# A fused attention and expert kernel: expert blocks written out, index copy and residual moved to GpSimd, row work of the first attention put in other slots

### What is the reference?

```python
# first attention: queries from x, keys and values from ctx (rotated keys) and from x
ln = layer_norm(latents);  xn = layer_norm(ctx)
q = (ln @ Wq);  k = concat(rope(xn @ Wk), ln @ Wk);  v = concat(xn @ Wv, ln @ Wv)   # 8 heads of 64
x = x + (softmax(q k^T / 8) @ v) @ Wo
# second part: x + ffn(layernorm(x)); within it an attention with 16 heads of 8, then experts
hn2 = layer_norm(h)                                  # 4096 rows
idx = argmax(hn2 @ gate_w + gate_b)                  # one of 8 experts for each row
y = relu(hn2 @ w1[idx] + b1[idx]) @ w2[idx] + b2[idx]
return x + h + y
```

### What does the change do?

In the first attention the row work is put in other slots: `ln_scale` and `ln_apply` from slot 1 to slot 0 of a group, `ln_apply` behind the first `normalise`; `ln_offset` ahead of the third `normalise`; the first `rope_add` behind the second `normalise`. DVE's `ln_stats` for a group moves from slot 1 to slot 3 of the group before. The loop has one iteration fewer, which is written out. In the expert stage the blocks are written out with no loop, ACT and DVE load one expert number for each block instead of two, and POOL, not DVE, copies the indices and adds the residual.

```diff
-            with eng.Fori(first, ITER - 1) as i:
+            with eng.Fori(first, ITER - 2) as i:
                 for j in range(UN):
                     slot(i, j)
-            for i in range(ITER - 1, ITER + 1):
+            for i in range(ITER - 2, ITER + 1):
...
-        def blocks_pipeline(eng, slot):
-
-            for n in range(-2, 4):
-                slot(n, n % 2)
-            with eng.Fori(2, (BLOCKS - 1) // 2) as i:
-                slot(2 * i, 0)
-                slot(2 * i + 1, 1)
-            for n in range(2 * ((BLOCKS - 1) // 2), BLOCKS + 4):
+        def blocks_pipeline(slot):
+
+            for n in range(-1, BLOCKS + 1):
                 slot(n, n % 2)
...
(SP)
-            with sp.Fori(1, BLOCKS // NR) as i:
-                for r in range(NR):
-                    load_rows(NR * i + r, r)
-            for n in range(NR * (BLOCKS // NR), BLOCKS):
+            for n in range(NR, BLOCKS):
                 load_rows(n, n % NR)
...
(POOL, first attention)
+                even, m, np_ = j % 2 == 0, 2 * (g + 1) + jj // 2, (j // GB + 1) % 2
+                if jj == 0 and valid(g + 2, GROUPS):
+                    ln_scale(g + 2, j // GB)
                 if jj == 2 and valid(g + 2, GROUPS):
                     ln_gain(g + 2, j // GB)
-                if j % 2 == 1 and valid(g + 1, GROUPS):
-                    rope_add(2 * (g + 1) + jj // 2, g + 1, (j // GB + 1) % 2, jj // 2)
+                    ln_offset(g + 2, j // GB)
+                if jj == 3 and valid(g + 1, GROUPS):
+                    rope_add(m, g + 1, np_, 1)
                 if valid(s, B):
                     normalise(s, j % 2)
-                if jj == 1 and valid(g + 2, GROUPS):
-                    ln_scale(g + 2, j // GB)
+                if jj == 0 and valid(g + 2, GROUPS):
                     ln_apply(g + 2, j // GB)
-                if jj == 2 and valid(g + 2, GROUPS):
-                    ln_offset(g + 2, j // GB)
+                if jj == 1 and valid(g + 1, GROUPS):
+                    rope_add(m, g + 1, np_, 0)
...
(POOL, experts)
+            def result_rows(n, q, r):
+
+                pool.wait_ge(hr_in[r], 16 * (n // NR + 1))
+                wait(pool, out_sent[q], 16 * (n // 2))
+                pool.tensor_copy(ids[q][:], hr[r][:, 2 * D:ROW]).then_inc(m_ids, 1)
+                pool.wait_ge(m_yb, n + 1)
+                pool.tensor_tensor(ys[q], yb[q], hr[r][:, D:2 * D], ALU.add).then_inc(m_y, 1)
+
             for n in range(BLOCKS):
+                result_rows(n, n % 2, n % NR)
...
(ACT)
+            of = {}
+
             def slot3(n, q):
                 if valid(n + 1, BLOCKS):
-                    e1 = expert(act, n + 1)
-                    w1_copy(n + 1, 1 - q, e1)
+                    of[n + 1] = expert(act, n + 1)
+                    w1_copy(n + 1, 1 - q, of[n + 1])
                 if valid(n, BLOCKS):
-                    e0 = expert(act, n)
-                    relu_half(n, q, e0)
-            blocks_pipeline(act, slot3)
+                    relu_half(n, q, of[n])
+            blocks_pipeline(slot3)
...
(DVE, first attention)
+            ln_stats(0, 0)
+
...
-                if jj == 1 and valid(g + 2, GROUPS):
-                    ln_stats(g + 2, par)
+                if jj == 3 and valid(g + 3, GROUPS):
+                    g_half[0] = i + 1 + par
+                    ln_stats(g + 3, (par + 1) % 2)
...
(DVE, experts)
-            def result(n, q, r, e):
+            def result(n, q, e):
                 dve.wait_ge(m_2_psum, n + 1)
                 wait(dve, m_y, n - 1)
                 dve.tensor_tensor(yb[q], bk[5 + q][:, 0:D], rowb[:, bass.ds(e * D + R_MB2 * D, D)],
                                   ALU.add).then_inc(m_yb, 1)
-                dve.wait_ge(m_yb, n + 1)
-                sent = n // 2 if isinstance(n, int) else n_half[0]
-                wait(dve, out_sent[q], 16 * sent)
-                dve.tensor_copy(ids[q][:], hr[r][:, 2 * D:ROW]).then_inc(m_ids, 1)
-                dve.tensor_tensor(ys[q], yb[q], hr[r][:, D:2 * D], ALU.add).then_inc(m_y, 1)
...
-                e1 = expert(dve, n) if valid(n, BLOCKS) else None
-                e2 = expert(dve, n - 1) if valid(n - 1, BLOCKS) else None
                 if valid(n + 1, BLOCKS):
-                    hT_copy(n + 1, (k + 1) % 2)
+                    hT_copy(n + 1, 1 - q)
                 if valid(n, BLOCKS):
-                    relu_half(n, k % 2, e1)
+                    relu_half(n, q, of[n])
                 if valid(n - 1, BLOCKS):
-                    result(n - 1, (k - 1) % 2, (k - 1) % NR, e2)
...
+                    result(n - 1, 1 - q, of[n - 1])
+                if n >= 0 and valid(n + 1, BLOCKS):
+                    of[n + 1] = expert(dve, n + 1)
```

More of the change, by code:

```diff
@@ L875, in residual @@
                 dve.tensor_tensor(xt, bO[:, 0:D], xt, ALU.add).then_inc(x1_done, 1)
+            ln_stats(0, 0)
             def slot(i, j):
                 s, g, jj, par = UN * i + j, 2 * i + j // GB, j % GB, j // GB
-                g_half[0] = i + 1
                 even = j % 2 == 0
@@ L1113, in result, with slot3 @@
                                   ALU.add).then_inc(m_yb, 1)
-                dve.wait_ge(m_yb, n + 1)
-                sent = n // 2 if isinstance(n, int) else n_half[0]
-                wait(dve, out_sent[q], 16 * sent)
-                dve.tensor_copy(ids[q][:], hr[r][:, 2 * D:ROW]).then_inc(m_ids, 1)
-                dve.tensor_tensor(ys[q], yb[q], hr[r][:, D:2 * D], ALU.add).then_inc(m_y, 1)
-            n_half = [None]
-            def slot3(n, k):
-                e1 = expert(dve, n) if valid(n, BLOCKS) else None
-                e2 = expert(dve, n - 1) if valid(n - 1, BLOCKS) else None
+            of = {0: expert(dve, 0)}
+            def slot3(n, q):
                 if valid(n + 1, BLOCKS):
-                    hT_copy(n + 1, (k + 1) % 2)
+                    hT_copy(n + 1, 1 - q)
                 if valid(n, BLOCKS):
-                    relu_half(n, k % 2, e1)
+                    relu_half(n, q, of[n])
                 if valid(n - 1, BLOCKS):
-                    result(n - 1, (k - 1) % 2, (k - 1) % NR, e2)
[L1133 to L1140, removed]
+                    result(n - 1, 1 - q, of[n - 1])
+                if n >= 0 and valid(n + 1, BLOCKS):
+                    of[n + 1] = expert(dve, n + 1)
+            blocks_pipeline(slot3)
         @block.tensor
@@ L1414, in rows_transpose @@
             def rows_transpose(n, r):
-                pe.wait_ge(hr_in[r], 16 * turn(n))
+                pe.wait_ge(hr_in[r], 16 * (n // NR + 1))
                 wait(pe, m_hT, n)
                 pe.transpose(bk[0][:, 0:P], hr[r][:, 0:D], ident).then_inc(m_hT_psum, 1)
-            def turn(n):
-                return n // NR + 1 if isinstance(n, int) else n_turn[0]
-            n_turn = [None]
             def layer1(n, q):
@@ L1442, in layer2, with slot3 @@
                 last.then_inc(m_2_psum, 1)
-            def slot3(n, k):
+            def slot3(n, q):
                 if valid(n + 1, BLOCKS):
-                    rows_transpose(n + 1, (k + 1) % NR)
+                    rows_transpose(n + 1, (n + 1) % NR)
                 if valid(n, BLOCKS):
-                    layer1(n, k % 2)
+                    layer1(n, q)
                 if valid(n - 1, BLOCKS):
[L1450 to L1460, removed]
+                    layer2(n - 1, 1 - q, expert(pe, n - 1))
+            blocks_pipeline(slot3)
 def kernel(x, ctx_1024, L0_xattn_gamma_x, L0_xattn_beta_x, L0_xattn_gamma_l, L0_xattn_beta_l, L0_xattn_Wq,
```

### What does the profiler show before the change?

The page is one execution under the profiler, slowest core; times in us unless marked ns, Lnnn a source line. Parts: engine busy times, 40 slices in busy tenths (PEclk is TensorE's granted clock), DMA queues, the critical chain, the costliest instruction groups (busy, mean ns, idle before and its releaser), DMA issues.

```text
span 677.3 us, 18188 instructions
## 1 busy us (share of the span) xinstructions
PE 584.1 (86%) x5605; PEld 453.8 (67%) x5606; DVE 415.9 (61%) x1163; ACT 381.4 (56%) x1114; POOL 420.5 (62%) x522
## 2 busy tenths in 40 slices
PE   2588999999999999999799999898998679888883
PEld 2367777777787777777545766666766548777772
DVE  0465666667766666666127878888988635555552
ACT  1256666666676676667516776575766415444440
POOL 5556767787667777784265767598996652333332
PEclk9979999999999999999999999899999969999997
DMA  4040655444445556990000000000000132222220
GB/s 171 18 154 17 264 165 161 129 135 127 120 145 163 163 163 179 289 276 12 1 0 2 1 4 2 9 18 33 18 33 26 57 102 71 69 67 60 65 59 8
DMA packets 46326, 60.27 MB, mean 89 GB/s; under 512 B 2612, under 2 KB 41783, under 8 KB 45760
## 3 DMA queue, kind: packets, MB, share of 16 engines
q1 hardware_dynamic: 43488, 53.26, 27.0%
q0 software_dynamic: 2784, 6.32, 2.7%
HBM read 18.26 MB, written 41.77 MB: 89 GB/s over the span
## 4 chain that ended last, share of the span: by engine, by line
PE 33%; POOL 22%; issue 17%; DVE 17%; DVEq 6%; ACT 1%; DMA 1%; POOLq 0%; SPq 0%; ACTq 0%
POOL kvn L506 7%; DVEq L387 4%; PE bank L1321 4%; DVE rs L860 4%; PE bank L1169 3%; PE bank L1307 3%; PE bank L1351 3%; PE bank L1297 3%; POOL kvn L513 3%; POOL pr L532 3%; POOL sc L498 2%; POOL kk_all L526 2%; PE bank L1219 2%; PE bank L1209 2%; PE bank L1200 2%
## 5 line engine op out<-in xcount | busy, mean ns | idle before, releaser
L532 POOL TENSOR_TENSOR pr<-pr,rsum 128x512 f32<-128x512 f32 x64 | 66.6, 1041 | 72.4 <-DVE rsum L868 72.4
L1169 PE MATMUL bank<-kvT,pw 128*128 128x256 f32 x384 | 101.6, 390 | 2.3 <-ACT qbd_all L671 1.4
L845 DVE TENSOR_REDUCE nmax<-bank 128x4 f32<-128x512 f32 x64 | 41.3, 686 | 100.4 <-PE bank L1200 100.4
L663 ACT ACTIVATE pr<-bank,nmax 128x128 f32<-128x128 f32 x256 | 91.2, 389 | 2.3 <-DVE nmax L845 2.3
L860 DVE TENSOR_TENSOR rs<-bank,cst 32x512 f32<-32x512 f32 x128 | 87.9, 687 | 2.3
L642 POOL DMA_INDIRECT out<-qbd_all,ids x39 | 38.3, 983 | 77.8 <-DVE qbd_all L1118 75.1
L682 ACT ACTIVATE prT<-bank 128x512 f32<-128x512 f32 x64 | 38.2, 597 | 73.9 <-PE bank L1209 73.9
L1169 PEld LDWEIGHTS bank<-kvT,pw 128*128 128x128 f32 x384 | 70.0, 196 | 11.7 <-ACT qbd_all L671 2.3
L1219 PE MATMUL bank<-prT,kvu 128*128 128x256 f32 x256 | 71.5, 402 | 3.5 <-ACT prT L682 3.5
L1228 PE MATMUL bank<-wvo,uT 128*128 128x128 f32 x512 | 65.7, 281 | 2.2 <-ACT uT L691 2.2
L1228 PEld LDWEIGHTS bank<-wvo,uT 128*128 128x128 f32 x512 | 59.6, 191 | 11.8 <-ACT uT L691 11.8
(11 more groups left out here) (144 smaller groups left out, 1302.7 us busy)
## 6 DMA issues: line engine op xcount, KB each, us to landing
sorted_rows<-fillb SPq DMA_DIRECT2D x14, 2441.5 KB, 11.5
kvraw<-kv_rows SPq DMA_DIRECT2D x16, 256.0 KB, 3.0
qbd_all<-sorted_rows SPq DMA_DIRECT2D x27, 128.5 KB, 2.1
x<-x_tiles SPq DMA_DIRECT2D x1, 2048.0 KB, 8.0
w1s<-moe_w SPq DMA_DIRECT2D x1, 2048.0 KB, 9.0
w2s<-moe_w SPq DMA_DIRECT2D x1, 2048.0 KB, 13.3
kk_all<-sorted_rows SPq DMA_DIRECT2D x12, 128.5 KB, 2.1
rowb<-rows SPq DMA_DIRECT2D x1, 1024.0 KB, 7.3
```

The costliest lines, as they stand in the source:

```text
L532: pool.tensor_tensor(pv, pv, rsum[q][:, 0:PAIRS].rearrange("p (a k) -> p a k", k=1) .to_broadcast([P, PAIRS, P]), ALU.mult).then_inc(p_nor ...
L663: last = act.activation(pr[q][:, p * P:(p + 1) * P], bS[q][:, p * P:(p + 1) * P], ACT.Exp, bias=nmax[q][:, p:p + 1], accum_out=esum[q][:, ...
L845: dve.tensor_reduce(nmax[q][:, 0:PAIRS], bS[q][:].rearrange("p (a k) -> p a k", a=PAIRS), AX.X, ALU.max, negate=True).then_inc(max_done, 1)
L1169: last = pe.matmul(out[:, a * GB * S:(a + 1) * GB * S], w[:, p * P:(p + 1) * P], kv.rearrange("p (b k) -> p b k", b=GB)[:, :, first:first ...
```

### How fast was the old version?

| what | value |
|---|---|
| time, median of 3 runs | 681.65 us (680.64 to 682.62) |
| profiled execution: its own time / its span | 679.08 us / 677.3 us |
| PE / DVE / ACT / POOL busy, share of the span | 86% / 61% / 56% / 62% |
| first attention, 80 to 180 us: PE / POOL / DVE / ACT busy | 94.00 / 72.84 / 65.21 / 67.91 us |
| expert stage, 600 to 640 us: PE / POOL / DVE / ACT busy | 33.66 / 13.74 / 20.73 / 17.73 us |
| first and last DMA_INDIRECT that writes `out` (39 of them), start | 563.8 us, 668.9 us |
| granted TensorE clock, 80 to 280 us / 560 to 640 us | 1.00 / 1.00 |

### What happened to the run time?

The kernel now needs 1.5% less time.

| | before | after |
|---|---|---|
| time, median | 682.13 us (680.64 to 685.60, 4 runs) | 672.94 us (670.36 to 676.21, 4 runs) |
| profiled execution: its own time / its span | 679.08 / 677.3 us | 672.88 / 671.1 us |
| ratio after / before | | 0.9845, 95% interval 0.9813 to 0.9878 |

The account below looks back on a forecast made before the run. The prediction took PE to become the expert stage's limit once DVE was relieved, with POOL off the path. From 681.65 us, 12 us less there and 2 us more in the first attention gave about 671.5 us, range 662 to 680.

Parts of the forecast that it names:

- 12 us less in the expert stage: Expert stage: PE loses 0.32 us a block of its 0.45 us wait for DVE's gain copy, over 38 blocks.
- 2 us more in the first attention: First attention: PE's wait moves one slot forward and is 1.4 us, about 0.2 us worse a group.
- POOL stays off the path: Expert stage: POOL's residual, 0.43 us, DMA issue, 0.98 us, and index copy stay under 2 us a block.
- PE becomes the limit: Expert stage: with work off DVE, PE limits the block and loses nearly all of its 0.45 us wait.
- The one for a slower time: Expert block period stays, first attention loses 0.3 us in each of 14 groups: 686 us; slower by over 0.3% had chance 0.06.
- The one for a faster time: First attention: PE's wait would vanish and take 16 us more away; no chance of its own given.

### Why the prediction's time held and one of its steps did not

The forecast was 671.5 us, from 12 us less in the expert stage and 2 us more in the first attention. Measured were 672.94 us, against 682.13 before.

**The main cause of the gain: DVE no longer closes the loop of the expert stage.** The forecast read it from DVE's 1.21 us without counted work a block and PE's 0.45 us wait behind it. That was right: taking either a register load and the loop, or the index copy and the residual, off DVE shortens the stage by 13.7 us or more. The 39 output DMAs took 105.1 us from first to last before and 93.4 us after, 11.7 us less, and with the expert part alone, the first attention as before, they took 93.9 us.

**The step that failed: "with the index copy that is under 2 us of a block, so POOL stays off the path", and with it that PE becomes the limit.** POOL, which got the index copy and the residual beside its output DMA, became the limit. Its chain in a block is the DMA's 1.00 us, then index copy and addition to 0.61 us after it, then 0.79 us before the next DMA starts: 2.41 us, where the stage runs at 2.46 us a block. The forecast added busy times and left the 0.79 us out, though the trace before has it between the end of DVE's residual (613.46) and the DMA (614.25). With the index copy and the residual put back on DVE, and everything else of the change kept, the DMAs took 83.9 us, 2.21 us a block, and the kernel 662.22 us in runs where the kernel before took 686.74 us. So one load and no loop, without the move, take 21.2 us off the stage (105.1 to 83.9), and both together only 11.7 us. The move alone, with loops and two loads, takes 13.7 us (105.07 to 91.33), with POOL's chain again 2.40 us. That it gives 2 us more than both is not firm: each is one trace, and three kernels with the same expert part, this one among them, had 92.2, 93.4 and 93.9 us.

**Why the size came out all the same: by luck.** The term was 0.32 us a block times 38 = 12 us. The measured difference is 2.77 - 2.46 = 0.31 us. But the 0.32 was a share of PE's wait for DVE, and what stopped the gain was POOL: with the index copy and the residual off POOL the period falls by 0.56 us. Two things were mis-sized in opposite ways, how far the rest could run and where it would be held. The register load was rightly taken as dear: a second, idle one on DVE in the kernel with the residual on DVE brought the DMAs from 83.9 to 97.5 us, 0.36 us a block.

The total has luck in it too. The two terms of the forecast, the expert stage and the first attention, came to -11.7 and +1.4 us in the profiled executions. What it had no term for came to another +4.1 us: -2.8 us to the first scores, +5.4 us in the second attention and +1.5 us in the stretches between and behind. The medians, 9.2 us apart, lie between the 6.2 us of that pair and the 10.3 us of the two terms.

**First attention.** The forecast said that the wait ahead of the third transposes would vanish and come back at the second ones as 1.4 us, since the row work overwrites what the late copy to `kvu` reads: 0.2 us worse a group, some 2 us in all (0.2 us in each of 14 groups would be 2.8). This mechanism was right. The trace after has 1.53 us there, 1.73 us of POOL waiting for the copy, and 1.4 us more from first to last scores; from 40 to 300 us PE waited 21.3 us in all for the softmax division, where before it waited 19.2 us. With that copy put at the head of DVE's slot, and nothing else changed, the scores took 270.7 us instead of 293.7 us, and the kernel 648.37 us in runs where the kernel before took 686.74 us. What the forecast missed is the start: the first scores came 2.8 us earlier. With the first attention's part alone, the kernel took 681.93 us; at an equal clock of 0.971 it took 680.47 to 682.14 us and the kernel before 681.84 to 684.03 us, so this part gains about 1 us.

**What was in no term: TensorE's clock in the untouched second attention.** That stretch took 172.2 us in the profiled execution before and 177.6 us in the one after, which had the lower granted clock, 0.50, from 520 to 530 us. The change is not needed for it: with the first attention as before the stretch took 179.0 us, and executions of the kernel before alone spread from 680.68 us at a clock of 0.973 to 691.78 us at 0.957. The Trainium skill, TensorE: Matmul & The Clock Gate, Part 1, says that the gate passes half of the pulses of 2.4 GHz in its throttled state and that the number of slow matmuls at a kernel's start differs between runs of one kernel. The 0.50 agrees with the half; the slow stretch here lies in the middle of the kernel, not at its start. Why this one execution fell at 520 us, after PE had been busy for 8.72 of 10 us as before, stays open.

**The rivals.** The one for a slower time had the block period stay where it was; it fell by 0.31 us. Its mechanism, POOL's longer chain to the DMA, was nevertheless the true limit, only 0.36 us below the old period instead of at it. The one for a faster time had the wait in the first attention vanish, 16 us less. In this change it did not; with the copy to `kvu` moved ahead it did, and that took 23 us off the scores.

### What carries over to other kernels?

Before work is moved to an engine, lay out that engine's whole chain for one step from starts in the timeline, the unlabelled time ahead of a DMA and after a register load included; the sum of busy times is not the period. When two changes free the same loop, try each alone: the second may hand the loop to a new limit, and together they can give less than one of them, as here 11.7 us against 21.2 us. When work is moved to an earlier slot, look up which buffer it overwrites and when the last reader of that buffer runs; move the reader too.

### What did the hardware show that was not expected?

- An indirect DMA on GpSimd that waits for fresh data starts 0.79 to 0.80 us after that data is written, by DVE (613.46 to 614.25 in the kernel before) or by GpSimd itself (603.24 to 604.04 after), and then is busy for 0.98 to 1.00 us. It is no fixed price of such a DMA: those that write `sorted_rows`, whose data is older, start 0.30 us after the end of the one ahead (0.30 us of idle time ahead of the one at 547.74 in the kernel before). Whether the 0.79 us can be hidden, by doing the index copy and the addition of a block ahead of the DMA of the block before, was not tried. The Trainium skill, Perfetto Trace Analysis, DMA Instruction — SWDGE (GPSIMD), says that the profile's end of such an instruction is the end of descriptor generation and not of the data's move; the trace of the kernel before agrees, with 0.98 us of busy time and 2.1 to 3.8 us to landing.
- A second register load of an expert number on DVE, with nothing reading it, cost 0.36 us a block in the kernel with the residual on DVE, though it never shows as busy time: DVE's stretch ahead of the gain copy is 0.38 us with one load, 1.0 us with two. Where POOL was the limit, two loads and a period of 2.40 us stood together.
- The same addition of 128x128 floats takes 0.28 us on DVE and 0.45 us on GpSimd, and the index copy 0.15 and 0.19 us.
